# Two transformer layers: maxima by four heads, a new order of steps, and the first half's first MLP product behind the attention

### Which function is being tuned?

```python
mod = silu(c) @ W_ada + b_ada          # six rows of 288: shift, scale, gate, twice
h = modulate(layernorm(x), shift1, scale1)
q, k, v = h @ W_qkv                     # 16 heads of 18 channels, 512 tokens
o = softmax(q @ k.T * 18 ** -0.5) @ v   # per head
x = x + gate1 * (o @ W_proj + b_proj)
h = modulate(layernorm(x), shift2, scale2)
x = x + gate2 * (gelu(h @ W_fc1 + b1) @ W_fc2 + b2)   # inner width 1152
```

### What was edited?

It changes the following.

- Maxima are handled by groups of four heads: one transposition of a 4-column tile per query tile, and high part and remainder are made after it, from PSUM, by ScalarE and VectorE. Before it was done by pairs of heads, with the split ahead of the transposition. `AHEAD` is 14 instead of 16; `s1` and `mx` share three PSUM banks, `s2` has two.
- The modulation rows of layer 0 are made in two products instead of three; a gate is a one-row matmul from the row already made, not a product with the weights again.
- The pre-attention activations have one tile per half (the other being the one that the MLP uses), so that the second half's norm, transposition and modulation run between the first half's products. The start of the attention has fewer steps ahead of it.
- The low parts of the tail weights are made by GpSimd (all but the very first), without the mask constant. Weight loads and splits have new places.
- Norm statistics run per tile of 128 tokens. GpSimd's constants are set behind the first norm's rstd.
- `EARLY_FC1 = 0`: the five units of the first half's first MLP product stand in `late_steps`, behind the attention. The second MLP product is cut into thirds of the inner width.

```diff
-AHEAD = 16
+AHEAD = 14
-MX_RING = 4
+MX_RING = 2
-ADA_ROWS = ((0, 1), (3,), (4,))
-ADA_GATE = (None, 2, 5)
+ADA_PARTS = (((0, 1), (2, 3, 4, 5)), ((0, 1), (2, 3), (4, 5)))
-S1_BANKS, S2_BANKS, PV_BANK, LIN_BANKS = (0, 1), (2,3, 4), 5, (6, 7)
+S1_BANKS, S2_BANKS, PV_BANK, LIN_BANKS = (0, 1, 2), (3, 4), 5, (6, 7)
...
+def heads_steps(layer):
+
+    steps = [("qk", layer, 0, 2), ("tr", 0, layer, 1), ("qk_out", layer, 0, 2), ("qk", layer, 0, 0), ("mod", 0, layer, 1)]
+    steps += sel_steps(layer, 0, 2) + [("qk_out", layer, 0, 0), ("split", 0, layer, 1), ("qk", layer, 0, 1)]
+    steps += sel_steps(layer, 0, 0) + [("qk_out", layer, 0, 1), ("v", layer, 0), ("v_out", layer, 0)]
+    steps += [("qk", layer, 1, 2)] + sel_steps(layer, 0, 1) + [("qk_out", layer, 1, 2), ("v", layer, 1), ("v_out", layer, 1)]
+    return steps + sel_steps(layer, 1, 2)
 
 def first_half_rest(layer):
-    at = [(-AHEAD, ("v", layer, HT)), (-AHEAD + 1, ("v_out", layer, HT)), (-AHEAD + 1, ("v", layer, HT + 1)),
...
+    at = [(-10, ("qk", layer, 1, 1)), (-9, ("qk_out", layer, 1, 1)), (-7, ("sel", layer, 1, 4)),
+          (-4, ("v", layer, 2)), (-3, ("v_out", layer, 2)), (-2, ("v", layer, 3)), (-1, ("v_out", layer, 3)),
+          (1, ("qk", layer, 1, 0)), (2, ("qk_out", layer, 1, 0))]
...
 def early_half(layer):
...
-    for u in range(PAIRS):
+    for u in range(EARLY_FC1):
...
 def late_steps(layer):
...
-    steps = [("gelu", layer, 0), ("tro", layer, 1), ("tro_hi", layer, 1), ("tro_lo", layer, 1)]
-    steps += [("hsplit", layer, 0, c) for c in range(3)]
-    steps += [("proj", layer, tt) for tt in late] + [("x1", layer, tt) for tt in late]
-    steps += [("ln_stats", 1, layer, 1), ("ln", 1, layer, 1), ("fc2", layer, 0), ("x2", layer, 0), ("tr", 1, layer, 1), ("mod", 1, layer, 1),
-              ("split", 1, layer, 1), ("fc2", layer, 1), ("x2", layer, 1)]
+    for u in range(EARLY_FC1, PAIRS):
+        steps += [("fc1", layer, 0, u), ("fc1_out", layer, 0, u)]
+    steps += [("tro", layer, 1), ("tro_hi", layer, 1), ("tro_lo", layer, 1), ("gelu", layer, 0)]
+    steps += [("proj", layer, 2), ("hsplit", layer, 0, 0), ("proj", layer, 3), ("hsplit", layer, 0, 1), ("x1", layer, 2),
+              ("stats", 1, layer, 2), ("x1", layer, 3), ("stats", 1, layer, 3), ("aggr", 1, layer, 1), ("hsplit", layer, 0, 2)]
+    steps += fc2(0, 0, 1, 2) + [("ln", 1, layer, 1)] + fc2(1, 0) + [("tr", 1, layer, 1)] + fc2(1, 1, 2)
+    steps += [("mod", 1, layer, 1), ("split", 1, layer, 1)]
...
 def attention_steps(layer):
...
-            if s % PER_PAIR == PER_PAIR - 1:
-                m = s // PER_PAIR
-                for off, kind in zip((2, 3, 5, 5), ("mx_hi", "mx_lo", "mx", "mx_out")):
-                    at[t + off].append((kind, layer, m))
+            if s % PER_GROUP == PER_GROUP - 1:
+                for off, kind in zip((2, 2, 3, 3), ("mx", "mx_hi", "mx_lo", "mx_out")):
+                    at[t + off].append((kind, layer, s // PER_GROUP))
...
+EARLY_FC1 = 0
+ADA_AT = (
+    [(-14, ("ada_row", 0, 1)), (-13, ("ada_t", 0, 1)), (-12, ("ada_gate", 0, 2)), (-11, ("ada_gate", 0, 5)),
...
         @block.tensor
...
-                    for k in range(3):
-                        rows = P if k < 2 else TAIL + 1
-                        last = mm(ps[:, 0:C], csil_bc[0:rows, k, :], buf[0:rows, k, b0:b0 + C], start=(k == 0), stop=(k == 2))
-                    last.then_inc(done, 1)
+                    mm(ps[:, 0:C], ones[32 * j:32 * j + 1, :], ada_rows[32 * j:32 * j + 1, 0:C], start=True, stop=True).then_inc(done, 1)
...
                 elif kind == "mx":
...
-                    pe.wait_ge(mx_lo, pair_no(layer, m) + 1)
+                    layer, g = args
+                    taken_out(pe, "s1", layer, PER_GROUP * g + PER_GROUP - 1)
                     ps, done = bank_to_fill(pe, *step)
                     for qt in range(2):
-                        last = tr(ps[0:4, P * qt:P * (qt + 1)], mx_part[:, r, qt, :, :].rearrange("p i a -> p (i a)").bitcast(F32), ident[:, :])
+                        last = tr(ps[0:GROUP, P * qt:P * (qt + 1)], mx[:, group_no(layer, g) % MX_RING, qt, :], ident[:, :])
```

More of the change, by code:

```diff
@@ L76, in stack_of, with ada_part @@
     return next(e for e, (u, ab) in enumerate(STACKS) if any(pair_heads(u, *x) == (which, p) for x in ab))
+def ada_part(layer, ch):
+    return next((n, part.index(ch)) for n, part in enumerate(ADA_PARTS[layer]) if ch in part)
 def schedule():
[L81 to L89, removed]
+    steps = [("ada_c",), ("ada_load", 0, 0), ("w_load", 0, W_QKV0), ("w_load", 0, W_QKV1), ("x_load",), ("w_load", 0, W_QKV_TAIL),
+             ("ada_load", 0, 1), ("ada_load", 0, 2), ("b2_load",)]
@@ L90, in schedule @@
+    steps += [("stats", 0, 0, 0), ("stats", 0, 0, 1), ("aggr", 0, 0, 0), ("sel_set",), ("ln", 0, 0, 0), ("tr", 0, 0, 0),
+              ("w_split", 0, W_QKV0), ("w_split", 0, W_QKV1), ("w_split", 0, W_QKV_TAIL)]
+    steps += [("stats", 0, 0, 2), ("stats", 0, 0, 3), ("aggr", 0, 0, 1), ("q_zero",), ("ada_row", 0, 0), ("ada_t", 0, 0),
+              ("ln", 0, 0, 1), ("mod", 0, 0, 0), ("split", 0, 0, 0)]
+    steps += [("w_load", 0, c) for c in FIRST_LOADS]
+    steps += heads_steps(0)
     for layer in range(LAYERS):
@@ L91, in schedule @@
         at = attention_steps(layer)
[L92 to L108, removed]
+        for more in (first_half_rest(layer), ADA_AT[layer], WEIGHTS_AT[layer], early_half(layer)):
+            for t, step in more:
+                at[t].append(step)
         steps.append(("attention", layer))
-        for t in range(-AHEAD, NS):
-            steps += at[t] + extra[t]
@@ L112, in schedule @@
-        for t in range(NS, NS + 8):
-            steps += at[t] + extra[t]
+        for t in range(-AHEAD, NS + 8):
+            steps += at[t]
         steps.append(("attention_end", layer))
@@ L174, in early_half @@
-    return at
-def late_steps(layer):
-    late = (HT, HT + 1)
-    steps = [("gelu", layer, 0), ("tro", layer, 1), ("tro_hi", layer, 1), ("tro_lo", layer, 1)]
-    steps += [("hsplit", layer, 0, c) for c in range(3)]
-    steps += [("proj", layer, tt) for tt in late] + [("x1", layer, tt) for tt in late]
-    steps += [("ln_stats", 1, layer, 1), ("ln", 1, layer, 1), ("fc2", layer, 0), ("x2", layer, 0), ("tr", 1, layer, 1), ("mod", 1, layer, 1),
-              ("split", 1, layer, 1), ("fc2", layer, 1), ("x2", layer, 1)]
-    more = layer < LAYERS - 1
-    if more:
[L188 to L193, removed]
+          (4, ("proj", layer, 0)), (6, ("proj", layer, 1)), (6, ("x1", layer, 0)), (7, ("stats", 1, layer, 0)),
@@ new lines, in early_half, with late_steps, fc2 @@
+          (8, ("x1", layer, 1)), (9, ("stats", 1, layer, 1)), (9, ("aggr", 1, layer, 0)), (11, ("ln", 1, layer, 0)),
+          (13, ("tr", 1, layer, 0)), (14, ("mod", 1, layer, 0)), (16, ("split", 1, layer, 0))]
+    for u in range(EARLY_FC1):
+        at += [(18 + 2 * u, ("fc1", layer, 0, u)), (19 + 2 * u, ("fc1_out", layer, 0, u))]
+    return [(EARLY_AT + t, step) for t, step in at]
+def late_steps(layer):
+    def fc2(tt, *chunks):
+        return [("fc2", layer, tt, c) for c in chunks]
+    steps = []
+    for u in range(EARLY_FC1, PAIRS):
[5 more added lines that the diff above has]
+    steps += [("mod", 1, layer, 1), ("split", 1, layer, 1)]
+    more = layer < LAYERS - 1
+    steps.append(("x2", layer, 0))
+    if more:
+        steps.append(("stats", 0, layer + 1, 0))
+    steps.append(("x2", layer, 1))
+    if more:
+        steps += [("stats", 0, layer + 1, 1), ("aggr", 0, layer + 1, 0), ("ln", 0, layer + 1, 0)]
+    for u in range(PAIRS):
+        steps += [("fc1", layer, 1, u), ("fc1_out", layer, 1, u)]
+        if u == 3 and more:
+            steps.append(("tr", 0, layer + 1, 0))
+        if u in (1, 2, 4):
+            steps.append(("hsplit", layer, 1, u // 2))
+    if more:
+        steps.append(("mod", 0, layer + 1, 0))
+    steps += fc2(2, 0, 1, 2) + [("x2", layer, 2)]
@@ L194, in late_steps @@
     if more:
-        steps += pre_steps(layer + 1, 0)[1:3]
-    steps += [("hsplit", layer, 1, c) for c in range(3)]
+        steps += [("split", 0, layer + 1, 0), ("stats", 0, layer + 1, 2)]
+    steps += fc2(3, 0, 1, 2) + [("x2", layer, 3)]
     if more:
[L198 to L207, removed]
+        steps += [("stats", 0, layer + 1, 3), ("aggr", 0, layer + 1, 1), ("ln", 0, layer + 1, 1)]
+        steps += heads_steps(layer + 1)
@@ L413, in ln_before, with group_no, pre_tile @@
             return norms[at - 1] if at else None
-        def pair_no(layer, m):
-            return NS // PER_PAIR * layer + m
+        def group_no(layer, g):
+            return NS // PER_GROUP * layer + g
+        def pre_tile(h):
+            return hact[h]
         def pv_read(eng, layer, n):
@@ L480, in qkv_over, with split_tail @@
                     taken_out(eng, "qk", 0, h, u)
+        def split_tail(eng, on, layer, chunk):
+            bias = W[layer]["b_qkv"] if chunk == W_QKV_TAIL else True
+            rows = 3 * TAIL + (2 if bias is not None else 0)
```

(72 more changed lines are left out.)

336 lines of the change are left out of this document (139 added, 197 removed).

### What did one profiled run look like?

How to read it: one execution, slowest core, us unless ns; L and a number is a source line. 1 busy time by engine, 2 the same in 40 slices (tenths; PEclk the granted TensorE clock), 3 DMA queues, 4 the chain that set the end, 5 groups by cost and what they waited for, 6 DMA issues and landing times.

```text
span 384.2 us, 5771 instructions; the slowest of 8 cores (372.0 to 384.2 us)
## 1 busy us (share of the span) xinstructions
PE 299.4 (78%) x2030; PEld 219.3 (57%) x2030; DVE 219.9 (57%) x435; ACT 150.8 (39%) x329; POOL 91.9 (24%) x72
## 2 busy tenths in 40 slices
PE   0159578775899999879479974587999998894897
PEld 0129554533555556457479964564656555664896
DVE  4534520758674888640466856378886886304632
ACT  1122411121465666544511221322766675655120
POOL 5700000935322004110040629202600000100310
PEclk9999869885899999989788995999899999997899
DMA  6950000622220003130000122002000000000000
GB/s 142 286 111 0 3 0 1 177 64 70 79 72 0 3 4 93 38 104 2 0 2 1 47 63 61 2 0 78 3 3 3 3 1 3 2 0 2 17 17 31
DMA packets 11740, 15.22 MB, mean 40 GB/s; under 512 B 3312, under 2 KB 8916, under 8 KB 11712
## 3 DMA queue, kind: packets, MB, share of 16 engines
q1 hardware_dynamic: 11712, 14.85, 14.1%
HBM read 14.12 MB, written 0.59 MB: 38 GB/s over the span
## 4 chain that ended last, share of the span: by engine, by line
PE 58%; DVE 17%; issue 14%; ACT 6%; POOL 3%; DMA 1%; SPq 0%; DVEq 0%; ACTq 0%; POOLq 0%
PE ps L563 15%; PE ps L709 7%; PE ps L691 7%; PE ps L672 7%; PE ps L754 5%; DVE mx L1069 4%; PE ps L651 3%; PE ps L652 2%; PE ps L606 2%; PE ps L564 2%; DVE mx_part L1076 2%; PE ps L617 1%; PE ps L585 1%; DMA ident<-ident_const 1%; PE ps L679 1%
## 5 line engine op out<-in xcount | busy, mean ns | idle before, releaser
L1069 DVE TENSOR_REDUCE mx<-ps 128x1 f32<-128x512 f32 x128 | 84.8, 687 | 35.7 <-PE ps L672 34.3
L866 ACT ACTIVATE probs<-ps 128x512 f32<-128x512 f32 x128 | 74.4, 589 | 52.0 <-PE ps L691 51.3
L672 PE MATMUL ps<-k_stack,q_stack 128*128 128x512 f32 x128 | 56.7, 450 | 11.4 <-DVE mx L1069 10.9
L691 PE MATMUL ps<-q_stack,k_stack 128*128 128x256 f32 x256 | 60.9, 325 | 0.5 <-ACT probs L866 0.5
L691 PEld LDWEIGHTS ps<-q_stack,k_stack 128*128 128x128 f32 x256 | 41.6, 200 | 24.0 <-issue 19.7
L709 PE MATMUL ps<-probs,v_sb 128*32 128x256 f32 x512 | 41.6, 397 | 2.9 <-ACT probs L866 2.8
L672 PEld LDWEIGHTS ps<-k_stack,q_stack 128*128 128x128 f32 x128 | 25.1, 198 | 20.5 <-DVE mx L1069 14.6
L563 PE MATMUL ps<-hpre,w_qkv 128*108 128x256 f32 (+1 forms) x144 | 25.1, 323 | 10.1 <-DVE hpre L1036 10.1
L754 PE MATMUL ps<-w_fc,hid 128*128 128x288 f32 x216 | 32.5, 311 | 0.2 <-DVE hid L1127 0.2
L651 PE MATMUL ps<-qk_hi,sel 128*128 128x256 f32 x64 | 21.5, 355 | 13.5 <-issue 13.2
L754 PEld LDWEIGHTS ps<-w_fc,hid 128*128 128x128 f32 x216 | 31.6, 203 | 0.5 <-DVE hid L1127 0.5
(11 more groups left out here) (128 smaller groups left out, 448.7 us busy)
## 6 DMA issues: line engine op xcount, KB each, us to landing
w_stage<-L_cond_W_fc SPq DMA_DIRECT2D x4, 576.0 KB
w_stage<-L_cond_fc_w SPq DMA_DIRECT2D x4, 576.0 KB
uf<-L_cond_ada_w SPq DMA_DIRECT2D x3, 576.0 KB
probs<-L_cond_W_ada SPq DMA_DIRECT2D x2, 576.0 KB
q_stack<-hid SPq DMA_DIRECT2D x64, 2.0 KB
w_stage<-L_cond_W_qkv SPq DMA_DIRECT2D x2, 432.0 KB
residual<-x SPq DMA_DIRECT2D x2, 288.0 KB, 6.3
uf<-L_cond_W_ada SPq DMA_DIRECT2D x1, 576.0 KB
```

The costliest lines, as they stand in the source:

```text
L672: mm(ps[:, :], q_stack[:, i, p, q0:q0 + P], k_stack[:, p, :], start=True, stop=True).then_inc(done, 1)
L691: last = mm(ps[:, HALF * a:HALF * (a + 1)], k_stack[:, p, P * kt:P * (kt + 1)], q_stack[:, i, p, :], start=True, stop=True)
L866: fn(probs[:, n % 2, t % GROUP, :], ps[:, :], ACT.Exp, scale=SCALE).then_inc(free, 1)
L1069: v.tensor_reduce(mx[:, no % MX_RING, qt, i:i + 1], ps[:, :], AX.X, ALU.max, negate=True).then_inc(free, 1)
```

### How fast was the old version?

| | us |
|---|---|
| median of 3 timed runs | 387.39 (383.16 to 391.04) |
| the profiled execution | 386.01, span 384.2 on the slowest core |
| TensorE matmul busy | 299.4 |
| VectorE busy | 219.9 |
| ScalarE busy | 150.8 |
| GpSimd busy | 91.9 |
| row maxima, VectorE, 128 reductions | 84.8 (687 ns each) |
| first MLP product, 216 of its matmuls (two layers, two halves) | 31.5 |

### What was predicted before the run?

TensorE was taken to set the pace in attention, so gains had to come from the starved stretches around it. Terms of 12, 2, 7, 8 and 2 us made 31, 387.4 to 356.4; predicted 357 us, range 343 to 376.

### Faster or slower?

New time over old: 0.8705, so faster.

The changed kernel takes 335.51 us (median of 4 runs, 334.22 to 336.34) against 386.93 us. The ratio, formed from the runs in which no die was in the chip's slower state, is 0.8705, interval 0.8609 to 0.8802. That is 51 us less, where 30 were forecast, and lies under the range of 343 to 376.

A forecast was written before the change was run, and what follows sets the result against it.

The forecast's parts named there:

- the start: Kernel start: GpSimd's copies and zeroing moved behind the first rstd, 2 us.
- The term for layer 0's lead-in: Before layer 0's attention: score products ahead of the gates, projection tail's split moved to GpSimd, 12 us.
- The term for the stretch between the layers: Starved TensorE between layers: second activation tile, earlier transposes and weight splits off the path fill it, 7 us.
- The term for the stretch behind each attention: Behind attention: first half's first MLP product fills the starved stretch, second starts by thirds; 4 us net per layer.
- The term for the maxima: Half as many maxima transposes and less VectorE work, 2 us.
- The way to the other side: Moved product bare behind both attentions (16 us), attention stalled 10 us, only first two terms' 21 us earned: about 392 us.
- the other part of the term: Behind each attention: the second MLP product can start by thirds; counted within the 4 us net per layer.

### Why was the prediction right in its direction and wrong in its size?

The forecast was faster by 30 us, to 357 us, with 343 as the lowest; the kernel took 335.5 us. The direction was right, and so was the main place: 19 of the 31 us summed up were set down for the two lead-ins. The size failed in the terms for the two lead-ins, the stretches from a layer's projections to its first second-score product: 12 and 7 us were taken, and they gave 31.5 and 18.2 us, 49.7 of the 51. A further 2 us were set down for the start, with GpSimd's copies and zeroing moved behind the first norm; it took 26.9 instead of 27.5 us on the slowest cores, less than the cores differ among themselves.

**The main cause that the runs show is the interleaving of the two token halves ahead of each attention, with an activation tile for each half.** Its step order lets TensorE make the first half's q, k and v while ScalarE and VectorE modulate and split the second half. With only this order undone in the changed kernel the time was 351.9 us, 16.3 us more; with only the interleaving (order, second tile, and v and q of the second half at later steps) and the maxima added to the kernel before it was 369.3 us, 17.6 us less than with the maxima alone (386.9). A third of the 51 us is thus shown from both ends. It is the largest cause that was run by itself; the rest is many parts. The same 120 matmuls ahead of layer 0's first score took 28.1 us in turn and 18.5 interleaved: TensorE idled 7.2 us instead of 1.9, and ran at a clock of 0.84 instead of 0.91.

As the parts were added one after the other, the times and the two lead-ins, on the slowest core, went so:

| kernel | time | layer 0's lead-in | layer 1's lead-in |
|---|---|---|---|
| before | 386.9 | 67.5 | 48.5 |
| with the maxima | 386.9 | 61.8 | 51.5 |
| and the interleaving | 369.3 | 49.0 | 45.7 |
| and GpSimd's splits held back | 360.2 | 51.8 | 36.2 |
| and the new form of rows and gates | 353.6 | 40.1 | 35.1 |
| the whole change | 335.5 | 36.0 | 30.3 |

They did not all run on the same chip; taken from each one's ratio to the kernel before on its own chip, the steps from row to row are 0, 17.9, 7.5, 6.9 and 17.8 us.

**The term for layer 0's lead-in (12 us) had too narrow a cause and well under half the size.** It rested on one visible stop, in which VectorE waited for the gate times bias and split the projection's tail ahead of the first maxima. Putting gates and tail back there in the changed kernel, where a gate is one short product, cost 2.7 us (338.2 us). In their old form, three products each, the gates ahead of the first score did hold the lead-in: moved behind it, with the maxima, the interleaving and the held-back splits in place and the tails still on VectorE, they took it from 51.8 to 41.9 us, but layer 0's attention grew by 20 us and the kernel by 8.0 (360.2 to 368.2). The stretch of 67.5 us was long in every part: the halves in turn (7.0 us in this layer when put back), the old form of rows and gates and layer 1's row products inside the lead-in (11.7 us of it when changed, 6.6 of the whole time), and a TensorE clock of 0.87 and 0.77 over its two parts. The second part's clock is no better after the change (0.71).

**The term for the stretch between the layers (7 us) was too small for the same reason.** The row that showed TensorE 4.4 of 10 us busy at a clock of 0.57 is the middle of a stretch of 48.5 us, which became 30.3. Two causes are shown: the halves in turn (8.8 us of it when put back), and GpSimd's weight splits. In the kernel before with maxima and interleaved halves, holding the splits back until the first score, and loading the second MLP weights later, took the time from 369.3 to 360.2 us, and in this stretch VectorE's copies took 0.42 and 0.28 us instead of 1.92 and 2.72. In the changed kernel, dropping GpSimd's wait alone cost only 2 us; GpSimd then had 10 us of splits in this stretch, where it was busy 22 us in the other kernel. That the further weights, which are loaded later there, make the difference is likely and was not run.

The Trainium skill, in "SBUF — State Buffer", section "Who interferes with whom", says that VectorE and GpSimd share a port pair, that where an instruction of VectorE needs it, whichever of the two issues first holds it for its whole instruction, and that on trn2 a reduction never contends. The traces agree on both: copies, scalar operations and products in SBUF took up to the length of a GpSimd instruction longer, and the 128 reductions took 687 ns on average before and 685 after, though GpSimd computed beside many of them.

**The term for the stretch behind each attention (4 us per layer) rested on moving the first half's first MLP product there, and the move is worth nothing.** With the product back under the last attention steps the kernel took 335.95 us instead of 335.5. The attention took 5.8 and 6.2 us more, and the stretch behind it 6.2 us less in each layer: the product costs TensorE 6 us in either place. The forecast took 7.9 us for it and had it fill a starved stretch. But the product lies in front of the wait that it was meant to cover: TensorE makes it, then transposes the second half's output, and only then waits for the copy of that transposition before it can project. That wait is 1.76 us with the product ahead of it and 1.76 us without, on all eight cores and in both layers. The chain of waits runs in both kernels from the transposition through that copy into ScalarE's 3.6 us of table load and GELU, and the second MLP product begins at 161.5 us in the one and at 160.9 in the other.

The stretch behind the attention did get shorter, by the other part of the term: with the product back in the attention it took 34.0 and 37.3 us in the two layers, against 38.3 and 38.7 before the change. The same wait was 3.94 us before, when GELU stood ahead of the output's copy on ScalarE. The new order of ScalarE's work and the second product by thirds were not run apart, so how these 4.3 and 1.4 us divide between them stays open.

**The term for the maxima (2 us) was also nothing by itself:** 386.9 us with them alone. They shortened the steps from first to second scores by 7.1 and 3.7 us, and that came back in the attention (2.4 and 1.5 us) and ahead of layer 1's first score (6.7 us). Why it came back there is not shown.

**The way to the other side happened only in small part.** It had the moved product lie bare behind both attentions (16 us) and the attention stalled by 10 us through the shorter lead of 14 steps and two banks for the second scores. The product does lie bare, 6 us per layer, but the attention gives back as much. The attentions are 3.3 and 4.0 us shorter in the whole change only because some 6 us of product were taken out of each: with the product back, layer 1's attention took 78.1 to 78.2 us on all eight cores, against 75.7 to 75.9 before. With the maxima alone, lead and banks included, the two attentions were 2.4 and 1.5 us longer on the slowest core. That is a cost of 2 to 4 us, not of 10, and which of lead, banks and added work causes it was not run.

**What stays open:** the last 18.1 us, from 353.6 to 335.5, as much as the interleaving gives, came with the rest of the change (tail splits on GpSimd, the copies of the sorting products shared out anew between ScalarE and VectorE, first score ahead of the gates, second MLP product by thirds, statistics by tile, loads and the start). The traces place 4.1 and 4.7 us of it in the lead-ins, 2.7 and 0.3 in the attentions and 2.8 and 1.3 behind them, after 6 us per layer are allowed for the moved product; these parts were not run one by one. Nor do the parts simply add, as the gates in their old form show.

### What carries over to other kernels?

When TensorE idles through a whole stretch at a reduced clock, size the gain by the stretch's length against the work in it at full clock, and not by the one stop that the chain of waits shows: the next wait stands behind it, and both fall together when independent work is interleaved. Before moving a product into a gap, ask whether the product comes before or after the point where the gap's own wait begins. And keep long GpSimd operations out of stretches where VectorE's copies are on the path; beside reductions, which GpSimd did not slow here, they have a better place.

### What did the runs show of the hardware?

VectorE's copies and scalar operations grew by up to a whole GpSimd instruction and not by a share of themselves: a copy of 0.28 us took 2.72 us beside GpSimd operations of 2.65 and 2.82 us. Short operations therefore suffer most; in the kernel before, a product of 128 by 3 elements took 2.58 us, and the remainder of the maxima, 128 by 4 elements, took 0.15 to 2.32 us.

A fall of the granted clock nearly doubles what stands behind a wait. After a wait of 5.53 us in the kernel before, the sorting products of 128x256 came every 0.21 us instead of every 0.12, and the window from 230 to 240 us shows a clock of 0.57, near the lower of its two levels (1.2 against 2.4 GHz); after the change the same stage stays at 1.00.
